# Norming and projecting the next attention chunk inside the present round, one shifted load for the odd down weights, and half stores

## The edit

In the attention stage, round b takes the statistics of its own output and of chunk b+1's input in one Newton chain (8 columns), then applies, transposes and begins to project chunk b+1 at once. The second layer's norm (4 columns) has a Newton chain of its own, and no combining rows are put between the steps of a chain. Round b combines rows up to chunk b+1, and up to half of chunk b+2 at its end. `slot_weights` moves to the next round. On all three engines the order within the round changes. The odd down weights are one load of the whole array, shifted by 64 columns, issued behind the last store of the normed chunk and of the router weights, in place of four strided loads issued ahead of them. Each block of expert outputs is stored in two halves, each as soon as its half is copied out.

```diff
+                for h, ready in enumerate((ysa_ready, ysb_ready)):
+                    sp.wait_ge(ready, n + 1)
+                    sp.dma_start(y_dram[bass.ds(b * BLK * P + h * 2 * P, 2 * P), :] ...
+                                 ).then_inc(y_half_stored[2 * par + h], 16)
...
-            for k in range(KH):
-                for h in range(2):
-                    sp.dma_start(at_even[:, k, :, h, 0, :], odd[:, k, :, h, 1, :]).then_inc(odd_loaded, 16)
             store_xn(2 * NCH - 1)
             sp.wait_ge(comb_ready, 1)
             sp.dma_start(comb_dram, expo.rearrange("p j n -> p (j n)")).then_inc(comb_stored, 16)
+            sp.dma_start(wd[I:P, 0:E * H - I], down[:, I:E * H]).then_inc(odd_loaded, 16)
             experts(1)
...
+                def norms(c):
+                    first, last = 0 if c else TT, 2 * TT if c < NCH else TT
+                    if c:
+                        dve.wait_ge(xa_ready, c)
+                    if c >= 2:
+                        dve.wait_ge(o_ready, c - 1)
+                    deviations(input_chain(c), range(first, last))
+                def second_norms(c):
+                    second_stats(c)
+                    if c:
+                        dve.wait_ge(xn_ready, NCH + c)
+                    deviations(second_chain(c), range(2 * TT, 3 * TT))
...
# VectorE, round b (bounds on b left out)
-    rows(b, 3); gate_out(b-1); combine_to((b+2)*FULL + 24); mask_kv(b); add_product(b-1)
-    router_top; out_stats(b); ranks; combine_to((b+3)*FULL); norms(b+2, rows between)
-    router_weights; combine_to((b+3)*FULL + 16); add_shared; project_rows(b+1)
-    shared_gate; slot_weights
+    rows(b, 3); slot_weights; combine_to((b+2)*FULL); mask_kv(b); in_stats(b+1); gate_out(b-1)
+    out_stats(b); norms(b+1); add_product(b-1); router_top; second_norms(b-1)
+    combine_to((b+2)*FULL + 4); rows(b+1, 0); rows(b+1, 1); u_rows(b+1, 0); ranks; rows(b+1, 2)
+    add_shared; u_rows(b+1, 1); combine_to((b+2)*FULL + 8); router_weights; shared_gate
+    combine_to((b+2)*FULL + 16)
# TensorE, round b
-    transpose_x; transpose_batch(b+1); transpose_out(b-1); route; out_product(b-1)
-    keys_values(b); query(b); shared_T; rank; shared_out; project(b+1)
+    transpose_x; keys_values(b); transpose_out(b-1); query(b); route; out_product(b-1)
+    transpose_batch(b+1); project_first(b+1); shared_T; rank; project_kv(b+1, 2); shared_out
+    project_u(b+1, 1); project_kv(b+1, 3)
# ScalarE, round b
-    exp_tanh(b, 3); xT_out; xaT_copy(b+1); oT_scaled(b-1); logits_out; qT copy; sT_out; exp
-    normed(b); apply_a(b+2); apply_second(b-1); project_out(b+1)
+    exp_tanh(b, 3); xT_out; qT copy; oT_scaled(b-1); logits_out; normed(b); apply_a(b+1)
+    xaT_copy(b+1); exp; exp_tanh(b+1, 0 and 1); u_tanh(b+1, 0); sT_out; apply_second(b-1)
+    exp_tanh(b+1, 2); u_tanh(b+1, 1)
```

More of the change, by code:

```diff
@@ L208, in macaron_kernel @@
         rs_ps = bank[2:4]
-        rank_ps = (bank[4], bank[0])
+        rank_ps = (bank[4], bank[4])
         sT_ps = (bank[5], bank[6])
@@ L289, in macaron_kernel @@
         ysb_ready = sem("ysb_ready")
-        y_stored = [sem(f"y_stored{i}") for i in range(2)]
+        y_half_stored = [sem(f"y_half_stored{i}") for i in range(4)]
         yb_loaded = [sem(f"yb_loaded{i}") for i in range(YR[0])]
@@ L359, in macaron_kernel, with input_chain, second_chain @@
         NEWTON = 13
+        def input_chain(c):
+            return 2 * c - 1 if c >= 2 else c + 1
+        def second_chain(c):
+            return min(2 * c + 4, 2 * NCH + 1)
         SMALL = 2
@@ L394, in store @@
                 n = f * NB + b
[L395 to L398, removed]
+                for h, ready in enumerate((ysa_ready, ysb_ready)):
+                    sp.wait_ge(ready, n + 1)
+                    sp.dma_start(y_dram[bass.ds(b * BLK * P + h * 2 * P, 2 * P), :]
+                                 .rearrange("(t p) h -> p t h", p=P),
+                                 ys[par][:, h * 2 * H:(h + 1) * 2 * H].rearrange("p (t h) -> p t h", t=2)
+                                 ).then_inc(y_half_stored[2 * par + h], 16)
             def experts(f):
@@ L430, in _ @@
                 load_d(i, w_reloaded)
-            at_even = wd[I:P, :].rearrange("p (k u h two c) -> p k u h two c", k=KH, h=2, two=2, c=I)
-            odd = down[:, :].rearrange("p (k u h two c) -> p k u h two c", k=KH, h=2, two=2, c=I)
-            for k in range(KH):
-                for h in range(2):
-                    sp.dma_start(at_even[:, k, :, h, 0, :], odd[:, k, :, h, 1, :]).then_inc(odd_loaded, 16)
             store_xn(2 * NCH - 1)
@@ L439, in _ @@
             sp.dma_start(comb_dram, expo.rearrange("p j n -> p (j n)")).then_inc(comb_stored, 16)
+            sp.dma_start(wd[I:P, 0:E * H - I], down[:, I:E * H]).then_inc(odd_loaded, 16)
             experts(1)
-            for par in range(2):
-                sp.wait_ge(y_stored[par], 16 * (NB_OF[0] + NB_OF[1]) // 2)
+            for h in range(4):
+                sp.wait_ge(y_half_stored[h], 16 * (NB_OF[0] + NB_OF[1]) // 2)
             for i in range(2):
@@ L522, in combine @@
             def combine(f):
-                for par in range(2):
-                    pool.wait_ge(y_stored[par], 16 * sum(NB_OF[0:f + 1]) // 2)
+                for h in range(4):
+                    pool.wait_ge(y_half_stored[h], 16 * sum(NB_OF[0:f + 1]) // 2)
                 ring = YR[f]
@@ L624, in ya_out @@
                 act_e.wait_ge(y_in_psum, 2 * n + 3)
-                act_e.wait_ge(y_stored[par], 16 * m)
+                act_e.wait_ge(y_half_stored[2 * par], 16 * m)
                 nc.scalar.activation(ys[par][:, 0:2 * H], y_ps[0][:, :], ACT.Copy).then_inc(ysa_ready, 1)
@@ L660, in apply_a @@
                 def apply_a(b):
-                    act_e.wait_ge(newton, NEWTON * (b + 1))
+                    act_e.wait_ge(newton, NEWTON * input_chain(b))
                     if b:
@@ L670, in apply_second @@
                 def apply_second(c):
-                    act_e.wait_ge(newton, NEWTON * (c + 4))
+                    act_e.wait_ge(newton, NEWTON * second_chain(c))
                     apply(NCH + c, nw[:, 2, 2 * TT:3 * TT], nw[:, 4, 2 * TT:3 * TT])
                 def normed(b):
-                    act_e.wait_ge(newton, NEWTON * (b + 3))
+                    act_e.wait_ge(newton, NEWTON * input_chain(b + 1))
                     for j in range(TT):
@@ L696, in u_tanh @@
                     nc.scalar.activation(u_th[:, k, :], u_in[k][:, :], ACT.Tanh, scale=0.5).then_inc(uth_ready, 1)
[L698 to L703, removed]
                 def xaT_copy(b):
@@ L717, in attention @@
                 xaT_copy(0)
-                project_out(0)
-                apply_a(1)
+                exp_tanh(0, 0)
+                exp_tanh(0, 1)
+                u_tanh(0, 0)
+                exp_tanh(0, 2)
+                u_tanh(0, 1)
                 for b in range(NCH + 3):
+                    second = NCH + b - 2
+                    routes = 0 <= b - 2 < NCH
                     if b < NCH:
                         exp_tanh(b, TT - 1)
[L723 to L726, removed]
+                    if routes:
+                        xT_out(second)
+                    if b < NCH:
+                        copy_out(kT_in_psum, b, mid_ps, lambda k: qT[:, k, :], qT_ready)
                     if 0 <= b - 1 < NCH:
                         oT_scaled(b - 1)
[L729 to L736, removed]
+                    if routes:
+                        logits_out(second)
                     if b < NCH:
                         normed(b)
-                    if b + 2 < NCH:
-                        apply_a(b + 2)
+                    if b + 1 < NCH:
+                        apply_a(b + 1)
+                        xaT_copy(b + 1)
+                    if routes:
+                        exp(second)
+                    if b + 1 < NCH:
+                        exp_tanh(b + 1, 0)
+                        exp_tanh(b + 1, 1)
+                        u_tanh(b + 1, 0)
+                    if 0 <= b - 3:
+                        sT_out(second - 1)
                     if 0 <= b - 1 < NCH:
@@ L743, in attention @@
                     if b + 1 < NCH:
-                        project_out(b + 1)
+                        exp_tanh(b + 1, 2)
+                        u_tanh(b + 1, 1)
             def last_chunk():
@@ L1039, in yb_out @@
                 dve.wait_ge(y_in_psum, 2 * n + 4)
-                dve.wait_ge(y_stored[par], 16 * m)
+                dve.wait_ge(y_half_stored[2 * par + 1], 16 * m)
                 nc.vector.tensor_copy(ys[par][:, 2 * H:4 * H], y_ps[1][:, :]).then_inc(ysb_ready, 1)
@@ L1111, in attention @@
                 stats_of = [0]
+                aggregated = [0]
                 def bn(col, src):
@@ L1117, in out_stats @@
                 def out_stats(b):
+                    dve.wait_ge(a_stats, aggregated[0])
                     for j in range(TT):
@@ L1129, in second_stats, with deviations @@
```

(102 more changed lines are left out.)

## The program it belongs to

```python
x = x + 0.5 * ffn(layernorm(x))          # 64 experts of width 64, top 8, and a shared expert
x = x + attn(layernorm(x))
x = x + 0.5 * ffn(layernorm(x))          # the same weights

def attn(x):                             # 16 heads of 16, each chunk by itself
    q = k = elu(x @ Wqk + bqk);  v = silu(x @ Wv + bv);  u = silu(x @ Wu + bu)
    out = q @ (k^T v)                    # by head
    return (u * (layernorm(out) * g + b)) @ Wo + bo
```

## Baseline

| | us |
|---|---|
| median of the runs | 1943.73 |
| profiled execution, own time | 1945.44 |
| its span | 1943.4 |
| TensorE busy | 1514.4 (78%) |
| VectorE busy | 1078.0 (55%) |
| GpSimd busy | 1063.3 (55%) |
| ScalarE busy | 667.7 (34%) |
| mean granted TensorE clock, share of full | 0.883 |

### One profiled run, no edit

The page is one execution under the profiler, slowest core; times in us unless marked ns, Lnnn a source line. Parts: engine busy times, 40 slices in busy tenths (PEclk is TensorE's granted clock), DMA queues, the critical chain, the costliest instruction groups (busy, mean ns, idle before and its releaser), DMA issues.

```text
span 1943.4 us, 30968 instructions
## 1 busy us (share of the span) xinstructions
PE 1514.4 (78%) x8322; PEld 1090.9 (56%) x8323; DVE 1078.0 (55%) x3272; ACT 667.7 (34%) x1328; POOL 1063.3 (55%) x1139
## 2 busy tenths in 40 slices
PE   5868699999999323566667763879999999898880
PEld 5643388888888202243444441368888888444440
DVE  5889644444444445467776655934344443566664
ACT  3429544444444111233333324924444444000000
POOL 2100277777777477777730000067777774777776
PEclk8769899999999656788888866989999999899995
DMA  6600166666666433333310073046666665444334
GB/s 254 174 12 1 38 198 200 207 202 205 205 203 205 128 104 104 105 112 109 111 52 11 23 248 69 1 143 206 203 203 202 208 201 179 123 121 116 116 116 126
DMA packets 154565, 269.35 MB, mean 139 GB/s; under 512 B 29111, under 2 KB 116090, under 8 KB 153213
## 3 DMA queue, kind: packets, MB, share of 16 engines
q0 software_dynamic: 52224, 142.68, 25.2%
q1 hardware_dynamic: 102268, 125.86, 20.9%
HBM read 176.05 MB, written 92.41 MB: 138 GB/s over the span
## 4 chain that ended last, share of the span: by engine, by line
PE 53%; DVE 21%; issue 8%; POOL 8%; DMA 6%; ACT 2%; SPq 2%; DVEq 0%; POOLq 0%; ACTq 0%
PE bank L1467 15%; PE bank L1448 14%; PE bank L1429 7%; DVE work L987 6%; PE bank L1458 4%; POOL wd L531 4%; DMA work<-y_dram,pos_u 4%; POOL work L531 3%; PE bank L1346 3%; PE bank L1524 2%; DVE x L1074 2%; DVE work L990 2%; PE bank L1564 2%; SPq L436 2%; DVE o_st L1114 1%
## 5 line engine op out<-in xcount | busy, mean ns | idle before, releaser
L517 POOL DMA_INDIRECT work<-xn_dram,idx x608 | 574.9, 946 | 601.0 <-DVE idx L1020 397.4
L531 POOL DMA_INDIRECT wd<-y_dram,pos_u x256 | 258.0, 1008 | 97.8 <-issue 63.1
L1467 PE MATMUL bank<-wd,work 64*128 x1216 | 302.7, 389 | 2.2 <-ACT work L621 1.8
L1448 PE MATMUL bank<-wgu,work 128*128 x2432 | 300.0, 277 | 2.2 <-DVE work L1026 1.9
L1448 PEld LDWEIGHTS bank<-wgu,work 128*128 128x128 f32 x2432 | 286.6, 194 | 3.6 <-issue 3.6
L531 POOL DMA_INDIRECT work<-y_dram,pos_u x224 | 213.6, 954 | 87.7 <-issue 54.5
L1033 DVE SCALAR_TENSOR_TENSOR work<-work,bank 128x256 f32<-128x256 f32 x152 | 64.0, 421 | 334.6 <-ACT work L616 334.6
L1467 PEld LDWEIGHTS bank<-wd,work 64*128 64x128 f32 x1216 | 215.3, 186 | 54.2 <-issue 27.6
L1429 PE MATMUL bank<-ident,work 128*128 128x128 f32 x1216 | 160.0, 275 | 23.4 <-DMA work<-xn_dram,idx 23.4
L1041 DVE COPY work<-bank 128x512 f32<-128x512 f32 x152 | 105.1, 691 | 127.4 <-PE bank L1467 127.4
L1524 PE MATMUL bank<-wgu 128*128 128x512 f32 x128 | 79.2, 751 | 116.1 <-DVE wgu L1207 114.2
(11 more groups left out here) (195 smaller groups left out, 1884.5 us busy)
## 6 DMA issues: line engine op xcount, KB each, us to landing
y_dram<-work SPq DMA_DIRECT2D x152, 512.0 KB, 3.3
wgu<-in_gate_up SPq DMA_DIRECT2D x8, 2048.0 KB, 10.3
work<-xn_dram,idx POOLq DMA_INDIRECT x608, 3.8
xn_dram<-work SPq DMA_DIRECT2D x16, 512.0 KB, 3.2
wd<-in_down SPq DMA_DIRECT2D x4, 2048.0 KB, 24.0
wd<-y_dram,pos_u POOLq DMA_INDIRECT x256, 2.8
result<-x SPq DMA_DIRECT2D x8, 512.0 KB, 3.3
work<-y_dram,pos_u POOLq DMA_INDIRECT x224, 2.8
```

Of the source, the lines that this page charges most:

```text
L517: nc.gpsimd.indirect_dma_start(out=xg[t % RING], out_offset=None, in_=xn_dram, in_offset=bass.IndirectOffsetOnAxis(ap=idx[:, t:t + 1], axis=0)
L531: nc.gpsimd.indirect_dma_start(out=yb[f][i % ring], out_offset=None, in_=y_dram, in_offset=bass.IndirectOffsetOnAxis(ap=pos_u[:, at_col:at ...
L1448: i = nc.tensor.matmul(gu_ps[par][:, t * P:(t + 1) * P], eT[par][:, k, t * P:(t + 1) * P], wgu4[:, k, bass.DynSlice(e, 2, step=2), :], sta ...
L1467: i = nc.tensor.matmul(y_ps[t // 2][:, (t % 2) * H:(t % 2 + 1) * H], aT[par][0:I, t * P:(t + 1) * P], wd4[0:I, :, bass.DynSlice(e, 2, step ...
```

## Expected

The prediction took the gathers of expert rows to pace the attention rounds. A reload some 57 us earlier and 12 us from the sync queue made 69 us less, taken as 64 for friction: 1880 us, range 1848 to 1915.

## On the chip

Faster: a run takes 2.3% less time than it did.

The kernel after takes 1899.8 us (median of four runs, 1898.25 to 1900.93); the ratio to before is 0.9773, 95% interval 0.9756 to 0.979. That is 44.0 us less; 63.7 us less was forecast.

The account below looks back on a forecast made before the run.

Parts of the forecast that it names:

- Fewer rows ahead: Attention rounds need only chunk b+1's gathered rows, one chunk fewer; chunk 2, at 782.99 us, gates round 1.
- Rounds at the pace of the gathers: Attention rounds follow the gathers, 42 to 44 us per chunk, bringing round 6 to 1005 us instead of 1061.17.
- The second Newton chain inside idle time: The second layer's own norm chain costs VectorE some 3 us a round, within its idle time.
- From round 6 to the last product: End of the attention stage, 64.7 us before, kept at 64 us; the weight reload then starts some 57 us earlier.
- The sync queue: Storing the last normed chunk ahead of the odd down weights' loads, whose issue held the queue 31.44 us, saves 12 us.
- The larger load under the positions: The larger shifted load of the odd down weights falls under the position work; no separate size given.
- the half stores: Storing each block of expert outputs in two halves gives about nothing.
- The way to slower: Norm in series with projection: rounds grow to 60 us, round 6 comes at 1083, time near 1980 us; slower 0.06.

## Afterwards

### Why the prediction was right in direction and 20 us too low

**The main cause.** The attention stage became shorter because each round asks for fewer gathered rows before it goes on: 64 instead of 88 at the first mask of keys and values, and none of chunk b+2 before its norms. The first mask came at 740.2 instead of 772.5 us (3.4 us of that is an earlier start of the gathers), and the last output product was added 32.5 us sooner. With the old bounds of rows put back into the new order, the kernel took 1930.45 instead of 1899.8 us, and the weight reload started at 1127.99 us, as before the change (1127.88). So at the old demand of rows the new order of work gave the stage nothing. It is still what allows the smaller demand, since the old order norms chunk b+2 in round b; the old order with the smaller demand was not run. The other part of the gain is the order on the sync queue. Undone one at a time, the two give back 30.7 and 11.4 of the 44.0 us.

**Fewer rows ahead, right.** The prediction made the rows of chunk 2, complete near 783 us, the gate of round 1. The mask of round 1 came at 785.74 us, right behind waits for the last two gathers of that chunk, as VectorE's timeline of the kernel after shows:

```profile
784.03 0.48 DVE L1084 SCALAR_TENSOR_TENSOR x<-wd,w,x 128x256 f32<-128x256 f32 x1 [2.62 <-DMA wd<-y_dram,pos_u]
785.33 0.48 DVE L1084 SCALAR_TENSOR_TENSOR x<-wd,w,x 128x256 f32<-128x256 f32 x1 [0.82 <-DMA wd<-y_dram,pos_u]
```

**Rounds at the pace of the gathers, wrong from round 2 on.** The prediction took the rest of a round of 46 us for waiting, let rounds run at the gathers' 42 to 44 us and put the product of round 6 at 1005 us. It was added at 1031.53 us, 26.5 us later. This is the step that failed, and it is most of the missing gain: the reload started 32.5 us earlier instead of 57. The 26.5 us have three parts.

About 3 us are the gathers: they took 44.5 us a chunk (the 96th of 256 was issued at 782.53 us) instead of 42.0 before, and this is the last one:

```profile
1005.24 1.50 POOL L538 DMA_INDIRECT wd<-y_dram,pos_u  x1 [0.30 <-issue]
```

Its row could have been added near 1008 us, an estimate from the 2.8 us between the 96th gather and its row. Five gathers took 3.65 or 4.45 us, each while VectorE added many rows back to back; whether that was the reason was not tested.

About 14 us are VectorE: the masks of rounds 0 to 2 stood behind a gather, 45.4 us apart, but round 2 took 46.3 us and the later ones 48.0 to 49.1, none with a wait of VectorE for a gather, and the mask of round 6, which needs the last row, stood at 1022.29 us.

The other 9.2 us are a place in the order: the product, which was added 0.3 us behind the mask, now stands 9.2 us behind it, after the norms.

**The second Newton chain inside idle time, wrong; it filled it.** A Newton chain works out the factors of a norm in 13 short steps, most of which need the one before. A second chain per round was to cost VectorE 3 us within its idle time. These rows of VectorE's timeline of the kernel after show one round: the first chain's first and last step, the wait for the product, the second chain, and part of the slot weights.

```profile
979.52 0.17 DVE L1158 TENSOR_SCALAR nw<-mv 128x8 f32<-128x8 f32 x1
...
981.80 0.17 DVE L1174 SCALAR_TENSOR_TENSOR nw<-mv,nw 128x8 f32<-128x8 f32 x1
983.57 0.69 DVE L1235 TENSOR_TENSOR x<-bank,x 128x512 f32<-128x512 f32 x1 [1.60 <-PE bank L1566]
986.11 0.69 DVE L1235 TENSOR_TENSOR x<-bank,x 128x512 f32<-128x512 f32 x1 [1.85 <-PE bank L1566]
...
990.71 0.24 DVE L1158 TENSOR_SCALAR nw<-mv 128x4 f32<-128x4 f32 x1
...
993.14 0.16 DVE L1174 SCALAR_TENSOR_TENSOR nw<-mv,nw 128x4 f32<-128x4 f32 x1
...
1013.66 1.61 DVE L867 MAX8 keys<-work 128x8 f32<-128x64 f32 x12
```

And of a round before: the rows between the steps and the two largest waits.

```profile
981.10 0.49 DVE L1074 SCALAR_TENSOR_TENSOR x<-wd,w,x 128x256 f32<-128x256 f32 x1
981.51 0.16 DVE L1170 TENSOR_SCALAR nw<-mv 128x12 f32<-128x12 f32 x1
...
986.84 0.15 DVE L1191 SCALAR_TENSOR_TENSOR nw<-mv,nw 128x12 f32<-128x12 f32 x1
...
998.94 0.29 DVE L1200 TENSOR_SCALAR wgu<-wgu 128x256 f32<-128x256 f32 x1 [3.25 <-ACT wgu L689]
...
1016.30 0.42 DVE L1229 TENSOR_TENSOR wgu<-bank,head_mask 128x256 f32<-128x256 f32 x1 [5.36 <-PE bank L1577]
```

The order did remove waits: the marked ones of this round of VectorE fell from 10.3 us (5.36 for keys and values, 3.25, 1.41 and 0.26 for ScalarE) to 6.1 (1.60 and 1.85 for the product, 1.57 and 0.42 for ScalarE, 0.47 and 0.20). But 13 Newton steps among 12 combined rows had cost about 0.9 us beside the rows (981.10 to 986.92, less 12 rows at 0.41 us, the pace of eight in a row, 3.25 us). Two chains without rows between the steps took 2.45 and 2.59 us, about 5 us in all. The 4 us lost there are the 4 us won on the waits, and the round stayed at 48 us. VectorE's busy share rose from 77 to 84%, and from round 3 on its own work sets the round: with 2.3 us of it left out that nothing in the rounds reads, a round took 2.2 us less, and the stage 5.9 to 7.0 us less.

**From round 6 to the last product, right in its size, in part by luck.** 64 us were kept from the product of round 6 to the last; it took 63.1 us (1031.53 to 1094.65). But the product of round 6 itself had moved 9.2 us behind its mask; from that mask the stretch grew from 66.3 to 72.4 us.

**The sync queue, right.** With the store of the last normed chunk ahead of the loads of the odd down weights, 12 us were estimated, without a sum, so that the size is in part luck. From reload to positions it is 58.91 us before and 45.83 us after; with the four strided loads put back ahead of the store the kernel took 1911.19 us, 11.4 us more. Their issue held the queue 46.09 us, and the store that the positions wait for stood behind it. The row of the forecast showed 31.44 us of that, one load of the four: the first was issued in 0.65 us, and the second took 31.44 us. They move runs of 64 columns, 256 bytes. The Trainium skill, "DMA: Bandwidth & Descriptors", section Specifications, gives 512 bytes as the least transfer at line rate. No run here shows the rate of such runs by itself; what the traces show is the issue: one load of 4080 KB in long runs was issued in 0.47 us, with loads ahead of it still under way, where 2048 KB in short ones took 46.09 us. Why the second of the four was held is not shown.

**The larger load under the positions, and the half stores, right.** The load of the odd down weights was issued at 1123.01 us with a median of 37.5 us to landing, and the next layer's gathers began at 1221.62 us. With the expert outputs stored whole again the kernel took 1899.96 us against 1899.8.

**The way to slower did not come.** Rounds of 60 us from a norm in series with the projection were feared. The series is there: in round 0 VectorE waited 9.91 us for ScalarE at the first projection behind the norm. But that round was as long as its gathers took, 45.5 us, and in the later ones VectorE had combined rows and the second layer's work to do meanwhile: the waits for ScalarE between the masks of rounds 5 and 6 were 1.57 and 0.42 us.

### What to carry to other kernels

A stage that feeds on a stream begins when its first step has what it asks for: count what each round demands before it can start, since rows not asked for ahead are a lead, most of which lasts to the end even where the round itself is no shorter (24 rows here: 28.8 us at the first mask, 20.3 us at the end). A forecast at the pace of the stream holds only until the engine that consumes it falls behind. A low busy share of the engine that runs the round is not yet a shorter round: what is rescheduled can cost it as much in dependent short steps as it saves in waits. And put the store that others wait for ahead of a strided load on the same queue.

### What was not expected of the hardware

A Newton step of 4 columns costs as much as one of 12 (0.16 to 0.17 us each), and in a chain without rows between about 0.20 us: a chain of 13 steps took 2.45 us with 8 columns and 2.59 us with 4, so a chain split in two costs about twice as much. Four strided loads of 512 KB in runs of 256 bytes held the sync queue for 44.55 and 46.09 us in two kernels, though the first of the four was issued in 0.65 us in both; six loads of 2 MB ahead of them took 3 us to issue together.
